# Attention rows kept in PSUM, and two biases made by products at the change of layers and at the end

### What is the reference?

```python
h = relu(layernorm(x))
q, k, v = heads(h @ Wq + bq), heads(h @ Wk + bk), heads(h @ Wv + bv)          # layer 0
s = where(adj > 0, q @ k.T / sqrt(32) + beta * adj, -9e15)
x = x + softmax(s) @ v
h = relu(layernorm(x))
q, k, v = heads(h @ Wq1.T), heads(h @ Wk1.T), heads(h @ Wv1.T + bv1)         # layer 1
s = q @ k.T / sqrt(384) + (adj + adj)
s = where(any(s != 0), s, -inf)                                             # per row
x = x + (nan_to_num(softmax(s)) @ v) @ Wo1.T + bo1
```

### Which lines change?

- `attn` of layer 1 moves from a double buffer in SBUF to the bank `ps_turn` of PSUM, which the transposes of `h_rows` use too. So VectorE makes `rows_low` ahead of `normalise`, `normalise` waits for `attn_low` of the graph before, and `turn_rows` waits for `attn_low` of its step.
- For the first eight graphs of layer 1 (passes 64 to 71) the bias of the values is one more matmul on a row of ones, and the low part is made on VectorE straight from PSUM, as in layer 0; GpSimd's `values_low` and the buffer `vals32` are not used there.
- For the last twelve graphs (passes 116 to 127) the output bias is one more matmul in `project_out`, and GpSimd's `add_out_bias` is left out. The two bias rows come by four small loads and are split once.
- In the drain (steps 128 and later) VectorE makes all twelve scores of a graph first, then the reciprocals, `guard` and `normalise`, then `finish`, and last `attn_low`. ScalarE makes the exponentials there ahead of `attn_high`. The ring of `top` is twice as long.

```diff
--- before.py
+++ after.py
@@ -35,6 +35,7 @@
 
 LOAD, STAT, ROOT, TURN, SPLIT = 11, 9, 6, 5, 4
 SCORE, EXP, LOW, ATTEND, LATE, OUT, STORE = 4, 5, 6, 7, 8, 9, 10
+ROWED_V, ROWED_O = GRAPHS + 8, PASSES - 12
 W_Q, W_K, W_V, W_O = range(4)
 FETCHED = [2, 0, 1, 5, 3, 4, 6]
 DMA = 16
...
@@ -92,12 +91,11 @@
         adj_in = sb("adj_in", [P, 2, BG, P])
         bias = sb("bias", [P, 2, BG, P])
         scores = sb("scores", [P, RING, HEADS, P])
-        top = sb("top", [P, RING, HEADS])
+        top = sb("top", [P, 2 * RING, HEADS])
         log_top = sb("log_top", [P, RING, HEADS - SHIFTED])
         probs = sb("probs", [P, 2, 2, HEADS, P], F16)
         probsT = sb("probsT", [P, 2, 2, HEADS, P], F16)
         recip = sb("recip", [P, HEADS])
-        attn = sb("attn", [P, 2, D])
         attn16 = sb("attn16", [P, 2, 2, D], F16)
         attnT = sb("attnT", [P, 2, 2, KT, P], F16)
         y = sb("y", [P, RING, D])
...
@@ -109,6 +107,7 @@
         ps_o = bank("ps_o")
         ps_turn = bank("ps_turn")
         zero_top = ps_o[:, HEADS * VW + 4:HEADS * VW + 4 + HEADS]
+        attn = ps_turn[:, 0:D]
         hidden = ps_s[:, 0:2, UNITS * P:(UNITS + 1) * P]
 
         s_w = [sem(f"s_w{n}") for n in range(RING)]
...
@@ -188,6 +187,10 @@
 
         def rows_of(k):
             return xin[:, k // BG % BLOCKS_IN, k % BG, :]
+
+        def rowed(k):
+
+            return k < ROWED_V
 
         def qk_bank(t, j):
 
...
@@ -309,8 +312,10 @@
             for k in range(2 * BG, 3 * BG):
                 load_rows(k)
             sp.dma_start(beta_col[:, :], beta.unsqueeze(0).to_broadcast([P, 1])).then_inc(s_small, DMA)
-            for dst, src in ((v_row[:, :], v1_bias), (o_row[:, :], o_bias)):
+            for n, (dst, src) in enumerate(((v_row[:, :], v1_bias), (o_row[:, :], o_bias))):
                 sp.dma_start(dst, src.unsqueeze(0).to_broadcast([P, D])).then_inc(s_small, DMA)
+                for row in (0, HD):
+                    sp.dma_start(rows32[row:row + 1, 1 + n, :], src.unsqueeze(0)).then_inc(s_small, DMA)
             load_adj(1)
             for n in range(RING, len(weights)):
                 load_weight(n)
...
@@ -344,7 +349,7 @@
             pool.wait_ge(s_consts, 3)
             nc.gpsimd.affine_select(out=ident[:, :], in_=ident[:, :], compare_op=ALU.is_equal, fill=0.0,
                                     base=0, pattern=[[1, P]], channel_multiplier=-1).then_inc(s_consts, 1)
-            nc.gpsimd.memset(rows32[:, 0, :], 0.0).then_inc(s_consts, 1)
+            nc.gpsimd.memset(rows32[:, 0:3, :], 0.0).then_inc(s_consts, 1)
 
             def first_normaliser(k):
 
...
@@ -448,7 +453,7 @@
             first_normaliser(0)
             first_normaliser(2)
             weight_low(2)
-            pool.wait_ge(s_small, 3 * DMA)
+            pool.wait_ge(s_small, 7 * DMA)
             nc.gpsimd.tensor_scalar(beta_col[:, :], beta_col[:, :], 1.0 / SCALES[0], 0.0, ALU.mult, ALU.add) \
                 .then_inc(s_beta, 1)
 
...
@@ -476,7 +481,7 @@
                     if layer_of(t - LATE) == 0:
                         add_residual(t - LATE)
                 else:
-                    if layer_of(t - ATTEND) == 1:
+                    if layer_of(t - ATTEND) == 1 and t - ATTEND < ROWED_O:
                         add_out_bias(t - ATTEND)
                     if exps:
                         shift(t - EXP)
...
@@ -490,7 +495,7 @@
                         add_residual(t - LATE)
                     if layer_of(t) == 1:
                         make_bias(t)
-                    if layer_of(t - 1) == 1:
+                    if layer_of(t - 1) == 1 and not rowed(t - 1):
                         values_low(t - 1)
                     if roots:
                         normaliser(t + ROOT)
...
@@ -522,7 +527,7 @@
 
             def values_high(k):
 
-                if layer_of(k) == 0:
+                if rowed(k):
                     act.wait_ge(s_v, k + 1)
                     src = ps_v[:, 0:D]
                 else:
...
@@ -584,7 +589,7 @@
                 if layer_of(k - 2) == 1:
 
                     act.wait_ge(s_attnT[k % 2], DMA * ((k - GRAPHS) // 2))
-                nc.scalar.activation(attn16[:, k % 2, 0, :], attn[:, k % 2, :], ACT.Copy).then_inc(s_attn_hi, 1)
+                nc.scalar.activation(attn16[:, k % 2, 0, :], attn, ACT.Copy).then_inc(s_attn_hi, 1)
 
             act.wait_ge(s_consts, 4)
             nc.scalar.activation(one_exp[:, :], log_scale[:, :], ACT.Exp).then_inc(s_one_exp, 1)
...
@@ -628,16 +633,21 @@
                     if exps:
                         exp_first(t - EXP)
                 else:
-                    if layer_of(t) == 1:
+                    if layer_of(t) == 1 and rowed(t):
+                        values_high(t)
+                        qk_high(t, 0)
+                    elif layer_of(t) == 1:
                         qk_high(t, 0)
                         values_high(t)
-                    if late == 1:
+                    if late == 1 and layer_of(t) == 1:
                         attn_high(t - LATE)
                     if layer_of(t) == 1:
                         qk_high(t, 1)
                     if exps:
                         exp_first(t - EXP)
                         exp_last(t - EXP)
+                    if late == 1 and layer_of(t) is None:
+                        attn_high(t - LATE)
                 if exps:
                     high_last(t - EXP)
                     high_first(t - EXP)
...
@@ -676,11 +686,11 @@
 
             def values_low(k):
 
-                if layer_of(k) == 1:
+                if not rowed(k):
                     dve.wait_ge(s_v, k + 1)
-                    if layer_of(k - 2) == 1:
-
-                        dve.wait_ge(s_v_lo, k - 1 - GRAPHS)
+                    if not rowed(k - 2):
+
+                        dve.wait_ge(s_v_lo, k - 1 - ROWED_V)
                     nc.vector.tensor_tensor(vals32[:, k % 2, :], ps_v[:, 0:D], v_row[:, :], ALU.add).then_inc(s_vals, 1)
                     return
                 dve.wait_ge(s_v_hi, k + 1)
...
@@ -751,38 +761,44 @@
                 nc.vector.reciprocal(recip[:, :], sums).then_inc(s_recip, 1)
                 if layer_of(k) == 1:
 
-                    nc.vector.scalar_tensor_tensor(zero_top, top[:, k % RING, :], 0.0, sums,
+                    nc.vector.scalar_tensor_tensor(zero_top, top[:, k % (2 * RING), :], 0.0, sums,
                                                    ALU.is_equal, ALU.mult).then_inc(s_guard, 1)
-                    dve.wait_ge(s_recip, k + 1)
-                    dve.wait_ge(s_guard, k - GRAPHS + 1)
-                    nc.vector.scalar_tensor_tensor(recip[:, :], zero_top, all_equal[:, 0:1], recip[:, :],
-                                                   ALU.is_lt, ALU.mult).then_inc(s_keep, 1)
+
+            def guard(k):
+
+                dve.wait_ge(s_recip, k + 1)
+                dve.wait_ge(s_guard, k - GRAPHS + 1)
+                nc.vector.scalar_tensor_tensor(recip[:, :], zero_top, all_equal[:, 0:1], recip[:, :],
+                                               ALU.is_lt, ALU.mult).then_inc(s_keep, 1)
 
             def normalise(k):
 
+                sums, r = heads(ps_o[:, 0:HEADS * VW])[:, :, 0:HD], recip[:, :].unsqueeze(2).to_broadcast([P, HEADS, HD])
                 if layer_of(k) == 1:
+
                     dve.wait_ge(s_keep, k - GRAPHS + 1)
-                    dst, ready = attn[:, k % 2, :], s_attn
+                    if layer_of(k - 1) == 1:
+
+                        dve.wait_ge(s_attn_lo, k - GRAPHS)
+                    nc.vector.tensor_tensor(heads(attn), sums, r, ALU.mult).then_inc(s_attn, 1)
                 else:
                     dve.wait_ge(s_recip, k + 1)
                     if k >= RING:
 
                         dve.wait_ge(s_store[k % RING], DMA * (k // RING))
-                    dst, ready = y[:, k % RING, :], s_y
-                nc.vector.tensor_tensor(heads(dst), heads(ps_o[:, 0:HEADS * VW])[:, :, 0:HD],
-                                        recip[:, :].unsqueeze(2).to_broadcast([P, HEADS, HD]), ALU.mult) \
-                    .then_inc(ready, 1)
+                    nc.vector.tensor_tensor(heads(y[:, k % RING, :]), sums, r, ALU.mult).then_inc(s_y, 1)
 
             def attn_low(k):
 
                 dve.wait_ge(s_attn_hi, k - GRAPHS + 1)
-                nc.vector.tensor_tensor(attn16[:, k % 2, 1, :], attn[:, k % 2, :], attn16[:, k % 2, 0, :],
+                nc.vector.tensor_tensor(attn16[:, k % 2, 1, :], attn, attn16[:, k % 2, 0, :],
                                         ALU.subtract).then_inc(s_attn_lo, 1)
 
             def finish(k):
 
                 dve.wait_ge(s_last, k - GRAPHS + 1)
-                dve.wait_ge(s_xo, k - GRAPHS + 1)
+                if k < ROWED_O:
+                    dve.wait_ge(s_xo, k - GRAPHS + 1)
                 dve.nop(nofuse=True)
                 dve.wait_ge(s_store[k % RING], DMA * (k // RING))
```

(53 more changed lines are left out.)

### Where does the old version spend its time?

One profiled execution on the slowest core, in us unless ns is written; L12 is line 12 of the kernel. 1 busy time (PEld: TensorE's weight loads), 2 busy tenths in 40 slices (PEclk: granted clock), 3 DMA queues, 4 the chain that ended last, 5 costly groups with the idle time before them and its releaser, 6 DMA issues.

```text
span 1010.9 us, 38471 instructions
## 1 busy us (share of the span) xinstructions
PE 946.9 (94%) x13696; PEld 618.4 (61%) x13696; DVE 880.5 (87%) x4428; ACT 870.2 (86%) x1865; POOL 907.4 (90%) x920
## 2 busy tenths in 40 slices
PE   4899999999999999998899999999999999999765
PEld 2456666666666666665556666666666666666432
DVE  5589999999989899987789999999999999989763
ACT  4599999999999999988788888888888888888660
POOL 3679999999999999999999999999999999999981
PEclk9999999999999999999999999999999999999877
DMA  8158999999999999999799999999999998987974
GB/s 288 55 106 176 194 191 191 200 200 186 181 191 202 175 203 186 186 193 159 151 180 184 186 166 189 181 181 194 167 194 182 179 191 174 161 169 151 174 157 110
DMA packets 510594, 179.00 MB, mean 177 GB/s; under 512 B 458306, under 2 KB 510404, under 8 KB 510404
## 3 DMA queue, kind: packets, MB, share of 16 engines
q1 hardware_dynamic: 510404, 176.56, 90.8%
HBM read 38.08 MB, written 25.17 MB: 63 GB/s over the span
## 4 chain that ended last, share of the span: by engine, by line
PE 50%; POOL 26%; issue 7%; DVE 6%; DMA 6%; SPq 3%; ACT 2%; POOLq 0%; DVEq 0%; ACTq 0%
PE ps_qk L912 19%; PE ps_v L912 17%; PE ps_o L990 7%; POOL probs L417 6%; POOL probs L411 6%; DMA probsT<-probs 5%; PE ps_s L974 4%; POOL scores L398 3%; PE ps_turn L903 2%; POOL vals L440 2%; DVE scores L723 2%; POOL xin L446 2%; DVE attn L779 1%; POOL rstd L387 1%; POOL y L423 1%
## 5 line engine op out<-in xcount | busy, mean ns | idle before, releaser
L723 DVE CUSTOM_DVE_ANT_0 scores<-ps_s,bias 128x128 f32<-128x128 f32 x1536 | 342.0, 285 | 0.0
L912 PE MATMUL ps_qk<-hT,w 128*128 128x512 f16 x1152 | 269.9, 379 | 3.4 <-DVE y L788 2.8
L557 ACT ACTIVATE scores<-scores,log_top 128x128 f32<-128x128 f32 x768 | 237.5, 392 | 6.9 <-POOL log_top L405 6.2
L411 POOL TENSOR_TENSOR probs<-scores,probs 128x768 f16<-128x768 f32 x128 | 214.0, 1672 | 5.5
L417 POOL TENSOR_TENSOR probs<-scores,probs 128x768 f16<-128x768 f32 x128 | 211.1, 1649 | 6.6 <-ACT probs L572 1.9
L912 PE MATMUL ps_v<-w,hT 128*128 128x384 f16 x1152 | 212.0, 330 | 2.5 <-issue 2.5
L398 POOL TENSOR_TENSOR scores<-scores,top 128x768 f32<-128x768 f32 x128 | 188.3, 1471 | 4.7 <-DVE top L723 4.7
L912 PEld LDWEIGHTS ps_qk<-hT,w 128*128 128x128 f16 x1152 | 112.1, 98 | 129.2 <-issue 8.2
L990 PE MATMUL ps_o<-vals,probsT 128*128 128x33 f16 x4608 | 137.8, 178 | 20.0 <-DMA probsT<-probs 16.8
L912 PEld LDWEIGHTS ps_v<-w,hT 128*128 128x128 f16 x1152 | 113.2, 99 | 69.9 <-issue 6.3
L990 PEld LDWEIGHTS ps_o<-vals,probsT 128*128 128x128 f16 x4608 | 129.0, 96 | 34.1 <-DMA probsT<-probs 27.6
(11 more groups left out here) (74 smaller groups left out, 1398.2 us busy)
## 6 DMA issues: line engine op xcount, KB each, us to landing
xin<-in_x_dram SPq DMA_DIRECT2D x64, 192.0 KB, 3.2
x<-y SPq DMA_DIRECT2D x64, 192.0 KB, 3.8
xin<-x SPq DMA_DIRECT2D x64, 192.0 KB, 3.5
out_dram<-y SPq DMA_DIRECT2D x64, 192.0 KB, 3.5
adj_in<-in_adj_dram SPq DMA_DIRECT2D x32, 256.0 KB, 3.8
probsT<-probs SPq DMA_TRANSPOSE x256, 4.0
scores<-in_L_gnn_Wv_dram SPq DMA_DIRECT2D x2, 576.0 KB, 6.8
scores<-in_L_gnn_Wq_dram SPq DMA_DIRECT2D x2, 576.0 KB, 7.4
```

The source lines that it names most:

```text
L411: nc.gpsimd.tensor_tensor(probs[:, k % 2, 1, 0:SHIFTED], scores[:, k % RING, 0:SHIFTED], probs[:, k % 2, 0, 0:SHIFTED], ALU.subtract).then ...
L557: ins = nc.scalar.activation(t, t, ACT.Exp, bias=log_top[:, k % RING, j:j + 1])
L723: ins = nc.vector.tensor_tensor_reduce(scores[:, k % RING, h, :], ps_s[:, j, P * u:P * (u + 1)], bias[:, k // BG % 2, k % BG, :], SCALES[l ...
L912: ins = nc.tensor.matmul(dst, stationary(a, t), moving(b, t), start=(row is None and t == 0 and n == 0), stop=(t == KT - 1 and n == 2))
```

### How long did it take before?

| | |
|---|---|
| median of 3 runs | 1011.7 us (1011.29 to 1012.65) |
| time of the profiled execution | 1012.64 us |
| its span | 1010.9 us |
| busy over the span: PE, DVE, ACT, POOL | 946.9, 880.5, 870.2, 907.4 us |
| busy from 480 to 520 us (40 us): PE, DVE, ACT, POOL | 34.11, 31.84, 32.97, 38.34 us |
| busy from 700 to 900 us (200 us): PE, DVE, ACT, POOL | 197.14, 187.39, 173.75, 190.54 us |
| busy from 950 to 1011 us (61 us): PE, DVE, ACT, POOL | 34.70, 29.08, 25.48, 34.58 us |
| granted TensorE clock in these three stretches | 0.96, 1.00, 0.68 of full speed |
| start of `attn_low` (L779) of graphs 120 and 125 of the passes | 951.99 and 989.40 us |
| `attn_low` in layer 1, shortest and median | 557 and 893 ns |

### What was predicted before the run?

The prediction took GpSimd to set layer 1's pace, TensorE close behind, and a loop of a single step to slow the drain: 1011.7 - 9 + 28, about 1030 us; it predicted 1029 us, range 1009 to 1037.

### What happened to the run time?

The kernel now needs 2.8% more time.

| | before | after |
|---|---|---|
| median | 1011.5 us (4 runs, 1010.92 to 1012.65) | 1041.43 us (4 runs, 1039.28 to 1043.81) |
| ratio after / before, 95% interval | | 1.0278 [1.0251, 1.0304] |
| span of the profiled execution | 1010.9 us | 1042.1 us |
| last `attn_low` ahead of the drain (graph 119) starts | 945.71 us | 948.33 us |
| `attn_low` of graphs 120, 125, 127 starts | 951.99, 989.40, 1001.95 us | 962.87, 1014.58, 1032.24 us |

Slower by 29.9 us. At graph 119 the changed kernel is 2.6 us behind, at the last `finish` 31.1 us: 28.5 us arise in the drain. It isn't one late event, but a slower beat: from graph 120 to 125 `attn_low` advances 51.7 us, 10.3 a step, where it advanced 37.4.

What follows compares the result with a forecast made beforehand.

Steps and rivals of the forecast that it cites:

- The drain's loop: Drain: attn_low behind finish closes a loop of a single step, 11 us against 7.5 a step before; five cost 17 us more.
- its price of 28 us: Drain: five loops 17 us, the first attn_low about 5 us later, the last two steps 6; together 28 us slower.
- about 5 us at the first graph: Start of the drain: the first attn_low starts about 5 us later, behind its finish.
- 6 at the last two: End of the drain: the last two steps add 6 us, since each waits for an output product.
- 9 us of gains ahead of the drain: Layer 1: value biases 5 us, five output biases 2 us and attn in PSUM 2 us, together about 9 us faster.
- 5 us for the value biases at the change of layers: Change of layers: eight values_low of 0.889 us leave GpSimd, at most 7.1 us; 5 credited, as TensorE has idle time.
- 2 us for five output biases: Ahead of the drain: five output-bias additions of 1.004 us leave GpSimd; 2 us credited, since TensorE is nearly full.
- 2 us for attention rows in PSUM: Layer 1: attn_low goes from 1.020 us towards 0.557 us and disturbs GpSimd less; 2 us credited.
- the credits: Layer 1 and the change of layers: the gains of 5, 2 and 2 us, together about 9 us.
- The clock: Drain: at full clock the output product would be half as long, a loop 1.4 us shorter, some 11 us in all.
- scores and exponentials put first: Drain: probabilities made early enough keep its old pace and the 9 us stay, 1003 us; faster by over 0.2%: 0.14.

### Why the direction was right, and the size was not

- **The cause.** In the drain, `attn_low` of graph k was put behind `finish` of graph k - 1. `finish` waits for an output product, which TensorE runs behind the product with the values of graph k + 1, which waits for low probabilities, which SyncE issues only behind the attention rows of the step before, which wait for `attn_low`. That closes a loop of one graph a turn, 10.3 us, where a turn of 12.6 us had moved on two graphs. The original kernel with this swap alone took 1043.07 us against 1012.28; the changed kernel without it 1019.2 us, where with it it took 1041.43; and with the swap, but SyncE issuing the low probabilities ahead of the attention rows in the drain, 1027.94 us. The alternative that the bank or the product biases cost the time falls with the first of these.
- **The drain's loop was foreseen, and its price of 28 us came out partly by luck.** The prediction had this loop, at 11 us against 7.5 a step, five times, with about 5 us at the first graph and 6 at the last two. Measured were 28.5 us (a lag of 2.6 us at the last `attn_low` ahead of the drain, 31.1 at the last `finish`). Its pieces differ: the first graph fell back by 8.3 us (5.8 with the swap alone), five loops cost 14.3 and not 17, the rest 5.9. A loop took 10.3 us, as the output product with its bias row took 2.57 us in most turns and not 2.89, and the issue of the attention rows 1.21 and not 1.4 to 1.8. So 3.3 us too little and 2.7 too much cancelled.
- **The step that failed: 9 us of gains ahead of the drain.** The prediction took GpSimd for the limit of layer 1, as it was busy 190.54 of 200 us, with TensorE close behind, and credited 5 us for the value biases at the change of layers, 2 us for five output biases and 2 us for attention rows in PSUM. Measured was no gain: at graph 119 three kernels with the whole change up to there stood 2.6 us behind, 0.8 ahead and 0.5 behind the original's profiled run, and a kernel with the original's own program up to there 1.4 us behind. The changed kernel with the swap undone and without the products for the value biases stood 2.15 us ahead. With the swap undone, putting the eight value biases back on GpSimd left the time at 1018.89 us instead of 1019.2, so the credit of 5 us was not there; what limits at the change of layers stays open. With the original kernel's output bias cut to one column GpSimd was busy 30 us less of 300, and four steps still took 31.9 us; the 30 us became a wait for VectorE. Relieving GpSimd gave nothing, as another engine stood at the same pace. Attention rows in PSUM took `attn_low` from 1020 to 557 ns, and four steps took 31.91 us instead of 31.89.
- **So the range missed.** Forecast were 1029 us and at most 1037; measured 1041.4. Without the credits the same sum is 1011.7 + 28 = 1039.7 us. The clock was named as the main doubt (up to 11 us less), yet it stayed low: the mean granted clock from 950 us to the end was 0.66 of full speed, where it had been 0.68, and 0.50, the lower of its two levels, in the last 10 us.
- **The other orders of the drain were left out of the sum.** The prediction named scores and exponentials put first only as a way to a faster kernel, 1003 us. With `attn_low` back in its place the new orders, with the output bias row, still cost 7.3 us in the drain: TensorE's scores, all twelve of VectorE's, the normalisation, the next product and the output product then follow each other, 9.0 to 9.5 us a step instead of 7.1 to 7.3 in the steps that still have scores. In the changed kernel this is mostly hidden under the longer loop. How much of the 7.3 us is ScalarE's order wasn't tried.
- **What does set the pace of layer 1.** TensorE and GpSimd lie within 1% of each other. With three of nine matmuls of the original kernel's output product left out, four steps fell to 30.3 us at best, but the average only to 31.8: TensorE's weight loads waited 16.1 us of 300 for transposed probabilities instead of 3.3, SyncE waited 16.7 us for GpSimd's part of them instead of 4.5, and 69% of the chain from 600 to 900 us were GpSimd's operations. GpSimd, busy 286 of 300 us in both kernels, waited for others only 2.4 us before and 2.1 us there. So the prediction was right that GpSimd has no slack, and wrong that taking work off it pays while TensorE stands at the same pace. That it is TensorE that holds 31.9 us then is argued from its 296.1 busy of 300 us; no run relieved both.

### What carries over to other kernels?

When two operations of one engine change places, follow what each waits for around all engines, the queue of the DMA issuer too, and count by how many tiles the loop moves on in a turn; a swap of two half-microsecond operations cost 29 us because a loop over two graphs became one over one. Before crediting work taken off an engine, ask what the next engine's pace is: GpSimd was 95% busy here, and 30 us less work of 300 gave nothing, as another engine, by its busy time TensorE, needed 31.9 us for four steps and GpSimd about 31.8. Of two engines so close, relieving one alone buys under 1%.

### What did the runs show of the hardware?

- The same subtraction on VectorE (128x384 float32 to float16) took 557 to 2022 ns, median 893, with its float32 operand in SBUF, and 556 to 559 ns with it in PSUM, from 600 to 900 us. The Trainium skill, "SBUF — State Buffer", section "SBUF: two separate sides", says that a VectorE operation with two SBUF inputs and a GpSimd operation that reads SBUF exclude each other for a whole instruction; the trace agrees, as of VectorE's operations only this one, with both inputs in SBUF, was lengthened, by up to 1.5 us, beside GpSimd operations of 1.65 us. Each of the 22 longer ones ended 0.41 to 0.42 us after the GpSimd operation did beside which it had started.
- The kernel with the swap alone has the program of the kernel before up to graph 119, and yet one group of four steps (`rows_low` of graphs 80 to 84) took 34.78 us where it took 31.89. Ahead of it the kernel stood 1.3 us ahead, after it 1.6 us behind, and at graph 119 still 1.4 behind: such a shift isn't won back, and a single profile says little of gains under 3 us.
